# Graph attention layer on one core: x and the adjacency also handed over transposed, instead of transposed on TensorE

## The edit

kernel() makes two more arrays: xT, each 128-row tile of x transposed and blocked so that one partition's data is contiguous, and adjT, the transpose of each adjacency. The kernel loads them by DMA (512 KB and 256 KB per tile) into tiles of their own. The transposes, the identity and the cast of the adjacency to float are gone. The splits read SBUF. With the four banks of the transposes free, the product has four banks, two per tile in turn, and TensorE waits on DVE's use of the banks two tiles back. x itself is loaded later, into one buffer in place of two, for the residual only. The adjacency stays int32 for counting and squaring, and the adjT tile is now split by rows of source nodes.

```diff
-        x_tile = sb("x_tile", [P, 2, T, D])
+        x_tile = sb("x_tile", [P, T, D])
+        xT_tile = sb("xT_tile", [P, 2, K, P])
-        adj_tile = sb("adj_tile", [P, T, N])
+        adj_tile = sb("adj_tile", [P, T, N], I32)
+        adjT_tile = sb("adjT_tile", [P, T, N], I32)
-        xT_ps = [psum(f"xT_ps{c}", [P, KB, P]) for c in range(2)]
-        adjT_ps = [psum(f"adjT_ps{c}", [P, T, P]) for c in range(2)]
-        Wh_ps = [psum(f"Wh_ps{h}", [P, BANK]) for h in range(2)]
+        Wh_ps = [psum(f"Wh_ps{i}", [P, BANK]) for i in range(4)]
+        wide_ps = psum("wide_ps", [P, BANK])
...
SyncE
+            def batch(b, first, last):
                 for t in range(T):
                     n = T * b + t
+                    if t < 2 or not last:
+                        sp.wait_ge(xT_low_ready, n + 1)
+                        load_xT(n + 2, t)
+                    if not first:
+                        sp.wait_ge(residual_ready, n - T + 1)
+                    load_x(n, t)
                     if not last:
-                        if not first:
-                            sp.wait_ge(residual_ready, n - T + 1)
-                        load_x(n + T, 1 - q, t)
-                        sp.wait_ge(adjT_done, n + 1)
+                        sp.wait_ge(adjT_low_ready, n + 1)
+                        load_adjT(n + T, t)
                         sp.wait_ge(cnt_ready, n + 1)
                         sp.wait_ge(adj_sq_ready, n + 1)
                         load_adj(n + T, t)
...
TensorE
-                    if t < T - 1:
-                        transpose_x(n + 1, visit, q, t + 1, False)
-                    elif not last:
-                        transpose_x(n + 1, visit + q, 1 - q, 0, False)
-                    transpose_adj(n, t, not first or t >= 2)
+                    pe.wait_ge(xT_low_ready, n + 1)
                     for h in range(HALVES):
-                        pe.wait_ge(Wh_a_ready, 2 * n + h - 1)
+                        if not first or t >= 2:
+                            pe.wait_ge(Wh_a_ready, 2 * n + h - 3)
                         for k in range(K):
-                            if h == 0 and k % KB == 0:
-                                pe.wait_ge(xT_low_ready, 2 * n + k // KB + 1)
                             if t == T - 1 and h == 1 and k == 2:
                                 pe.wait_ge(wide_ready, b + 1)
...
ScalarE
-            def split_x(n, t):
-                for c in range(2):
-                    act.wait_ge(xT_done, 2 * n + c + 1)
-                    nc.scalar.activation(xT_high[:, t % 2, c * KB:(c + 1) * KB, :], xT_ps[c][:],
-                                         ACT.Copy).then_inc(xT_high_ready, 1)
+            def split_x(b, n, t, start=False):
+                act.wait_ge(xT_loaded[t % 2], 16 * (2 * b + t // 2 + 1))
+                if not start:
+                    act.wait_ge(Wh_done, 2 * n - 2)
+                nc.scalar.activation(xT_high[:, t % 2, :, :], xT_tile[:, t % 2, :, :],
+                                     ACT.Copy).then_inc(xT_high_ready, 1)
...
-                    act.wait_ge(adjT_done, n + 1)
-                    nc.scalar.activation(adjT[:, :, t * P:(t + 1) * P], adjT_ps[t % 2][:],
-                                         ACT.Copy).then_inc(adjT_ready, 1)
+                    act.wait_ge(adjT_loaded[t], 16 * (b + 1))
+                    if not first and t == 0:
+                        act.wait_ge(hp_done, 2 * T * b)
+                    nc.scalar.activation(adjT[:, t, :], adjT_tile[:, t, :], ACT.Copy).then_inc(adjT_ready, 1)
...
VectorE
-                if k == K - 2:
-                    adj_to_float(0, 0)
-            split_x(1, 1)
             dve.wait_ge(a_loaded, 16)
...
                 for t in range(T):
                     n = T * b + t
                     if not first:
-                        add_x(n - T, 1 - q, t)
+                        add_x(n - T, b - 1, t)
                     if t < T - 1 or not last:
                         split_x(n + 1, t + 1)
-                    if t < T - 1:
-                        adj_to_float(b, t + 1)
-                    elif not last:
-                        adj_to_float(b + 1, 0)
-                    count_neighbours(n, t, False)
+                    count_neighbours(b, n, t, first and t == 0)
                     split_adj(n, t)
                     if t == T - 1:
                         dve.wait_ge(adj_sq_ready, n + 1)
                         nc.vector.tensor_scalar(wide_row[:], adj_sq_sum[:], WIDE * WIDE, None, ALU.is_gt, ALU.add,
                                                 accum_out=wide_rows[:]).then_inc(wide_ready, 1)
...
kernel()
+    xT = x.reshape(B, N // P, P, D // P, P).transpose(0, 1, 4, 3, 2)
+    adjT = adj.transpose(0, 2, 1).reshape(B, N // P, P, N)
```

More of the change, by code:

```diff
@@ L42, with gat_layer @@
 BIG = 3.0e38
-def gat_layer(nc, x, adj, W, a, out):
+def gat_layer(nc, x, xT, adj, adjT_rows, W, a, out):
     B, N, D = x.shape
@@ L52, in gat_layer @@
     HB = BANK // F
-    KB = BANK // P
-    assert T == 4 and HALVES == 2 and K == 2 * KB and B % 2 == 0 and N == BANK
+    assert T == 4 and HALVES == 2 and B % 2 == 0 and N == BANK
     x_rows = x.rearrange("b (t p) d -> (b t) p d", p=P)
     adj_rows = adj.rearrange("b (t p) n -> (b t) p n", p=P)
+    xT_rows = xT.rearrange("b t p k i -> (b t) p k i")
+    adjT_rows = adjT_rows.rearrange("b t p n -> (b t) p n")
     out_rows = out.rearrange("b (t p) d -> (b t) p d", p=P)
@@ L92, in gat_layer @@
         a_sum = sb("a_sum", [P, D])
-        ident = sb("ident", [P, P])
         nonzero = sb("nonzero", [P, N], mybir.dt.bfloat16)
@@ L120, in gat_layer @@
         exp_place_last = [elu_neg[:, 0, :], elu_neg[:, 1, :], Wh_a[:], a_sum[:]]
-        xT_ps = [psum(f"xT_ps{c}", [P, KB, P]) for c in range(2)]
-        adjT_ps = [psum(f"adjT_ps{c}", [P, T, P]) for c in range(2)]
-        Wh_ps = [psum(f"Wh_ps{h}", [P, BANK]) for h in range(2)]
+        Wh_ps = [psum(f"Wh_ps{i}", [P, BANK]) for i in range(4)]
         hp_ps = [psum(f"hp_ps{h}", [P, BANK]) for h in range(2)]
+        wide_ps = psum("wide_ps", [P, BANK])
         W_loaded = [sem(f"W_loaded{i}") for i in range(T)]
         a_loaded = sem("a_loaded")
-        x_loaded = [[sem(f"x_loaded{q}{t}") for t in range(T)] for q in range(2)]
+        x_loaded = [sem(f"x_loaded{t}") for t in range(T)]
+        xT_loaded = [sem(f"xT_loaded{i}") for i in range(2)]
+        adjT_loaded = [sem(f"adjT_loaded{t}") for t in range(T)]
         adj_loaded = [sem(f"adj_loaded{t}") for t in range(T)]
         out_stored = [sem(f"out_stored{t}") for t in range(T)]
-        ident_ready = sem("ident_ready")
         W_high_ready = sem("W_high_ready")
@@ L138, in gat_layer @@
         a_sum_ready = sem("a_sum_ready")
-        adj_float = sem("adj_float")
-        xT_done = sem("xT_done")
-        adjT_done = sem("adjT_done")
         Wh_done = sem("Wh_done")
@@ L176, in over_batches @@
         def over_batches(eng, batch):
-            batch(0, 0, 0, True, False)
+            batch(0, True, False)
             with eng.Fori(0, B // 2 - 1) as turn:
-                batch(2 * turn + 1, turn, 1, False, False)
-                batch(2 * turn + 2, turn + 1, 0, False, False)
-            batch(B - 1, B // 2 - 1, 1, False, True)
+                batch(2 * turn + 1, False, False)
+                batch(2 * turn + 2, False, False)
+            batch(B - 1, False, True)
         block = ctx.enter_context(nc.Block())
@@ L188, in _, with load_x, load_xT, load_adjT @@
         def _(sp):
-            def load_x(n, q, t):
-                sp.dma_start(x_tile[:, q, t, :], x_rows[n, :, :]).then_inc(x_loaded[q][t], 16)
+            def load_x(n, t):
+                sp.dma_start(x_tile[:, t, :], x_rows[n, :, :]).then_inc(x_loaded[t], 16)
+            def load_xT(n, t):
+                sp.dma_start(xT_tile[:, t % 2, :, :], xT_rows[n, :, :, :]).then_inc(xT_loaded[t % 2], 16)
             def load_adj(n, t):
-                sp.dma_start(adj_tile[:, t, :].bitcast(I32), adj_rows[n, :, :]).then_inc(adj_loaded[t], 16)
+                sp.dma_start(adj_tile[:, t, :], adj_rows[n, :, :]).then_inc(adj_loaded[t], 16)
+            def load_adjT(n, t):
+                sp.dma_start(adjT_tile[:, t, :], adjT_rows[n, :, :]).then_inc(adjT_loaded[t], 16)
             def store(n, t):
@@ L197, in store @@
                 sp.dma_start(out_rows[n, :, :], z[:, t, :]).then_inc(out_stored[t], 16)
-            load_x(0, 0, 0)
+            load_xT(0, 0)
             for k in range(T):
@@ L204, in _ @@
                 sp.dma_start(z[:, k - T, :], W_rows[:, k, :]).then_inc(W_loaded[k - T], 16)
+            load_xT(1, 1)
+            load_adjT(0, 0)
             load_adj(0, 0)
-            load_x(1, 0, 1)
             sp.dma_start(elu_neg[:].rearrange("p q d -> p (q d)"),
@@ L209, in _ @@
             for t in range(1, T):
+                load_adjT(t, t)
                 load_adj(t, t)
-                if t > 1:
-                    load_x(t, 0, t)
```

(114 more changed lines are left out.)

## What the kernel has to compute

```python
Wh  = x @ W                                    # (512,1024) @ (1024,1024), float32
e   = leaky_relu(Wh1 + Wh2, 0.2)               # per row and head: Wh times the two halves of a, summed
att = softmax(where(adj == 0, -9e15, e))       # over the 512 neighbours
att = att * adj                                # adj also serves as the weights
x   = layernorm(x + elu(att @ Wh))
```

## Where the time went without the edit

| what | value |
|---|---|
| median of 3 runs | 2093.47 us |
| span of the profiled execution | 2091.8 us |
| busy: PE, DVE, ACT | 98%, 70%, 48% |
| chain that ended last | PE 97%; transposes L246 5%, L254 3% |
| PE transposes of x (L246) | x1024, 134.3 us busy |
| PE transposes of adj (L254) | x512, 76.9 us busy |
| PE waits, whole span | 15.9 us issue, 6.5 us DMA of x, 2.1 us DVE xT_low |
| DMA engines, queue q1 | 24.1% of 16 engines' span, 173.04 MB |
| granted clock, 1000 to 1100 us | 1.00, PE busy 100.00 us of 100 |

### Its profile

One profiled execution on the slowest core, in us unless ns is written; L12 is line 12 of the kernel. 1 busy time (PEld: TensorE's weight loads), 2 busy tenths in 40 slices (PEclk: granted clock), 3 DMA queues, 4 the chain that ended last, 5 costly groups with the idle time before them and its releaser, 6 DMA issues.

```text
span 2091.8 us, 30496 instructions
## 1 busy us (share of the span) xinstructions
PE 2051.2 (98%) x9792; PEld 1702.1 (81%) x9792; DVE 1455.6 (70%) x2953; ACT 1013.6 (48%) x1641; POOL 246.7 (12%) x1036
## 2 busy tenths in 40 slices
PE   8999999999999999999999999999999999999996
PEld 6888888888888888888888888888888888888885
DVE  5677766777667677666776767767677676776676
ACT  3345554445544455444554445554445444455446
POOL 0011111111111111110111111111111111111112
PEclk9999999999999999999999999999999999999998
DMA  5122222222222222222222222222222222222211
GB/s 216 47 76 87 91 76 77 77 98 90 81 73 82 84 86 91 76 76 77 86 91 76 76 77 87 97 70 80 73 100 86 87 80 73 81 86 91 76 46 71
DMA packets 56741, 175.41 MB, mean 84 GB/s; under 512 B 6288, under 2 KB 6288, under 8 KB 56464
## 3 DMA queue, kind: packets, MB, share of 16 engines
q1 hardware_dynamic: 56592, 173.04, 24.1%
HBM read 105.91 MB, written 67.11 MB: 83 GB/s over the span
## 4 chain that ended last, share of the span: by engine, by line
PE 97%; issue 1%; DMA 1%; ACT 0%; POOL 0%; SPq 0%; DVE 0%; POOLq 0%; DVEq 0%
PE Wh_ps L262 23%; PE Wh_ps L264 22%; PE Wh_ps L263 22%; PE hp_ps L282 11%; PE hp_ps L280 11%; PE xT_ps L246 5%; PE adjT_ps L254 3%; DMA x_tile<-in_x 0%; DMA z<-in_W 0%; PE adjT_ps L325 0%; POOL rstd L662 0%; POOL var_eps L660 0%; ACT z L359 0%; SPq L193 0%; SPq L201 0%
## 5 line engine op out<-in xcount | busy, mean ns | idle before, releaser
L262 PE MATMUL Wh_ps<-W_high,xT_high 128*128 128x512 f32 x2048 | 816.4, 399 | 2.1 <-DVE xT_low L443 2.1
L264 PE MATMUL Wh_ps<-W_high,xT_low 128*128 128x512 f32 x2048 | 801.2, 391 | 0.0
L263 PE MATMUL Wh_ps<-W_low,xT_high 128*128 128x512 f32 x2048 | 798.5, 390 | 0.0
L466 DVE TENSOR_TENSOR Wh_low<-Wh_ps,Wh_high 128x512 fp32r<-128x512 f32 x256 | 176.9, 691 | 432.3 <-ACT Wh_high L398 432.3
L264 PEld LDWEIGHTS Wh_ps<-W_high,xT_low 128*128 128x128 f32 x2048 | 385.3, 188 | 84.0
L262 PEld LDWEIGHTS Wh_ps<-W_high,xT_high 128*128 128x128 f32 x2048 | 385.6, 188 | 78.1 <-DVE xT_low L443 2.5
L263 PEld LDWEIGHTS Wh_ps<-W_low,xT_high 128*128 128x128 f32 x2048 | 386.2, 189 | 76.6
L280 PE MATMUL hp_ps<-Wh_high,adjT 128*128 128x512 f32 x1024 | 398.5, 389 | 0.0
L282 PE MATMUL hp_ps<-Wh_low,adjT 128*128 128x512 f32 x1024 | 398.4, 389 | 0.0
L398 ACT ACTIVATE Wh_high<-Wh_ps 128x512 fp32r<-128x512 f32 x256 | 152.9, 598 | 404.1 <-PE Wh_ps L264 404.1
L527 DVE TENSOR_TENSOR z<-hp_ps,att_scale 128x512 f32<-128x512 f32 x256 | 176.9, 691 | 151.1 <-PE hp_ps L282 146.8
(11 more groups left out here) (70 smaller groups left out, 1632.8 us busy)
## 6 DMA issues: line engine op xcount, KB each, us to landing
x_tile<-in_x SPq DMA_DIRECT2D x128, 512.0 KB, 3.3
out<-z SPq DMA_DIRECT2D x128, 512.0 KB, 3.6
adj_tile<-in_adj SPq DMA_DIRECT2D x128, 256.0 KB, 2.9
z<-in_W SPq DMA_DIRECT2D x8, 512.0 KB, 5.3
elu_neg<-in_a SPq DMA_DIRECT2D x1, 1024.0 KB, 8.9
```

Of the source, the lines that this page charges most:

```text
L262: nc.tensor.matmul(Wh_ps[h][:], high, W_high[:, k, cols], start=(k == 0), stop=False)
L263: nc.tensor.matmul(Wh_ps[h][:], high, W_low[:, k, cols], start=False, stop=False)
L264: return nc.tensor.matmul(Wh_ps[h][:], low, W_high[:, k, cols], start=False, stop=(k == K - 1))
L466: nc.vector.tensor_tensor(Wh_low[:, t, cols], Wh_ps[h][:], Wh_high[:, t, cols].bitcast(F32), ALU.subtract).then_inc(Wh_low_ready, 1)
```

## Measured

The kernel now needs 9.0% less time.

The changed kernel takes 1905.59 us (median of 4 runs, 1904.45 to 1908.08) against 2094.13 us for the kernel before in the same session: a ratio of 0.9099, 95% interval 0.9086 to 0.9112. The prediction was 1928 us with a range of 1916 to 1940. The direction and the bulk were right; the gain came out some 23 us larger than forecast, outside the range.

The account below looks back on a forecast made before the run. The prediction took TensorE, busy for 98% of the span, as the bound: 2093.5 - 174 (transposes) + 6 (wait per batch) + 3 (start) = 1928.5, taken as 1928 us, range 1916 to 1940.

Parts of the forecast that it names:

- the 12 transposes per tile: TensorE's queue: transposes and the slower restart behind them cost 1.36 us per tile, 174 us for 128 tiles.
- inside the loop matmul follows matmul: TensorE's loop: busy for 98% of the span, so what leaves its queue leaves the end if no wait replaces it.
- The wait on `wide_rows`: TensorE waiting for DVE's wide_row, ready about 7.0 us in, wanted at 6.8: about 0.2 us per batch, 6 us.
- The start: First tiles: tile 1 is split only behind a_sum, estimated to add 3 us.
- The rival was the clock: TensorE without light transposes gets a lower clock grant; at mean 0.90, 2142 us; called unlikely, slower side given 0.03.
- The extra 100 MB of DMA traffic: Added loads: DMA busy rises from 25% to an estimated 40%, off the path, with 10.9 us of cover per tile.

## Review

### Why the prediction was right on the gain and too small by 23 us

**The main cause of the gain is what left TensorE's queue, as forecast.** The argument was that TensorE bounds the kernel, that the 12 transposes per tile cost 1.36 us including the slower restart behind them, and that 128 tiles make 174 us. With the one small `wide_rows` matmul in each batch as a mark, a batch of four tiles in the steady loop went from 63.83 to 58.47 us. With the 0.09 us that one wait became longer (below) this is 5.45 us, 1.36 us per tile. The proof that it is queue time: with the loads by DMA, the splits and the four banks of the changed kernel kept, and twelve idle transposes per tile put back on TensorE, the batch took 63.85 us again and the kernel 2089.8 us, against 2092.6 us for the kernel before and 1905.6 us for the changed one.

**The step that failed is that the length of TensorE's program was left out.** The prediction said that "inside the loop matmul follows matmul", and its sum counted only transposes, one wait and the start. The 15.9 us of "issue" idle time in the profile before, 14 gaps ahead of the transposes, stood in it at nothing, without a reason. Those gaps, one at each of the 14 jumps back to the top of the loop, vanished, and between marks they account for 18.9 us. They came from fetching code: before the change 140 instruction packets of 16 KB (2.29 MB / 140) were moved, about nine for each of 14 turns beside a dozen others, and after it 12 in all, none of them from 180 to 1820 us, where the loop repeats. With the kernel before left as it was, all transposes included, and only a never-taken branch shortened, so that the loop body fell from 864 to 736 matmuls and transposes, the packets fell to 12, the gaps were gone and the time was 18.0 us less. With the changed kernel left as it was and a never-taken branch lengthened, from 768 back to 864, the packets rose to 140 and the 14 gaps came back without any transpose (1956.1 us against 1905.6; the rest of the 50 us are mainly stalls at another jump, whose condition stays open). The boundary lies somewhere between 768 and 864 such operations, each recorded as a weight load and a matmul; it was not narrowed further, nor was the length separated from where the code lies. The Trainium skill, "Runtime: NRT & Kernel Launch", section "Instruction fetch mechanics", says that instructions are fetched in 16 KiB blocks, and that "A taken branch whose target isn't in the current 2-page window forces a DMA fetch of the target page before execution can continue". The block size and the stall agree with these packets and gaps; a window of two pages does not, as the changed kernel repeats its body of at least 768 matmuls from 190 us on with only 3 packets in all. The same section also gives TensorE a memory of 2048 instructions. With two recorded instructions per matmul or transpose the body that stayed has at least 1536 and the one that did not at least 1728. Waits and branches are not in these counts, so whether that figure is the boundary is not shown.

**The wait on `wide_rows` was forecast as 0.2 us per batch, 6 us in all.** It is there but smaller: from the last matmul ahead of it to the second behind it are 0.86 us (1049.61 to 1050.47), where before the change it was 0.77 us. 0.09 us in 30 batches (the first and the last have none) is 2.6 us, so the term was 3.4 us too large. Most of that was rounding: the prediction took DVE's `wide_row` at "about 7.0 us" after the tile's first product, where its own rows give 7.29 - 0.41 = 6.88, against the 6.8 us at which TensorE wants it. Measured it was 6.92 us (1049.96 - 1043.04). DVE finished `wide_row` at 1049.96 and TensorE went on at 1050.02, so the wait on DVE, which had slack before, now ends last by a hair.

**The start was forecast 3 us worse and is about 1 us worse.** TensorE's waits for data in the first tiles grew from 8.6 to 11.5 us, and yet the first batch's mark came 4.33 us earlier, where four tiles without transposes alone would give 5.4.

The three are 18.9 + 3.4 + 1.9 us, less the 1.2 us of two odd batches: 23.0 us, against the 22.9 us between the sum of 1928.5 us and the 1905.6 us measured.

**The rival was the clock, and it did not come.** The fear was a lower grant for TensorE without the light transposes between the matmuls. From 1000 to 1100 us the granted clock was 1.00 with TensorE busy for 99.98 us, and over the span 0.996.

**The four PSUM banks are no part of the gain in the loop.** With two banks and everything else of the change, a batch took the same 58.47 us; TensorE waited 6.09 us for a bank once, at the second tile of the run, in place of 2.70 us for another operand. The kernel took 1911.1 us against 1905.6 in another session. The spans of the profiled executions show 3.9 us of that, 3.0 at the start and 0.9 in one gap of the first turn that is not for a bank. The extra 100 MB of DMA traffic cost nothing either: in the loop TensorE never waited for a load.

### What to carry to other kernels

Where one engine is busy for 98% of the span, price a removed instruction by the starts of its neighbours on that engine, restart included; here 1.36 us per tile held to the hundredth. Then look at what idle time is called "issue" and whether it recurs once per turn of a loop: if instruction packets are in the list of DMA queues in proportion to the turns, the body does not stay on the chip, and every instruction in it counts, also those of a branch that is never taken. Shortening such a branch is then a change of its own, worth 18 us here with no work removed.

### What the runs showed of the hardware that was not expected

- Code that never runs costs time. 96 matmuls more in a branch that is not taken made the changed kernel 50 us slower (1905.6 to 1956.1 us), with 14 gaps of 0.9 to 1.5 us at the turn and 16 gaps, 1.6 us each on average beyond the pitch, at every second jump over the branch.
- The fetching was all or nothing: 12 packets in the whole run in the three kernels with 736 or 768 matmuls and transposes in the body, 140 in the three with 864.
- A wait's named releaser can be wrong at such a stall: 11 of the 16 gaps at the jump were put down to DVE's Wh_low, of which the first matmul behind the gap does not read the half that was being written. In the five others that matmul started while the same operation was still running.
- Behind one of the 30 gaps, of 1.78 us, the granted clock fell to 0.61 (421.0 to 425.3 us), and the 0.43 us from start to start in place of 0.23 cost another 1.6 us. That the gap caused it is not shown: gaps of 1.80 and 1.91 us were followed by the usual 0.23 us.
